# Selective scan blocks: five of eight states with du times B on TensorE, C on GpSimd, and y summed token-major

### Which function is being tuned?

```python
x_dbl = einsum('bkdl,kcd->bkcl', xs, xproj_w)          # xs: 4 orders of the 1024 tokens
dts, Bs, Cs = x_dbl[:, :, :R], x_dbl[:, :, R:R+N], x_dbl[:, :, R+N:]
delta = softplus(einsum('bkrl,kdr->bkdl', dts, dt_w) + dt_b)
A = -exp(A_logs)
# for each token t, in order:
h = exp(d_t[..., None] * A) * h + (d_t * u_t)[..., None] * B_t[:, :, None, :]
y_t = einsum('bkdn,bkn->bkd', h, C_t)
# then
ys = ys + Ds * xs
y = layer_norm(sum of the 4 directions, each put back in token order) * silu(z)
```

### What does the change do?

In each group of eight, states 0, 2, 3, 5, 6 are of kind D and states 1, 4, 7 of kind O.

- O: as before, with two buffers of `db` and `hc` instead of four.
- D: ScalarE writes the exponential to SBUF (`h`, four buffers). TensorE writes du*B into the PSUM pair: du is kept transposed (`duT`, tokens on partitions), and for each chunk of 128 tokens a matmul multiplies it by a diagonal of B. VectorE scans into `h`. GpSimd multiplies `h` by C.
- The diagonals, 8 chunks of 128x128 for each D state of a half, are written by ScalarE (identity scaled by a column of B transposed), beside the steps of the last tile of the half before. They take the room of the B rows of D states, which are no longer loaded.
- y is summed with tokens on partitions: eight transposes of 128x128 per state accumulate in PSUM, three steps behind. Ds*xs comes in by a matmul with a diagonal. Transposing y at the end of the image is gone; between the second and third direction each tile of y is turned (`turn`) through the spare banks.

```diff
+KIND = "DODDODDO"
+BEHIND = 3
@@ gpsimd
+                def times_b(s):
+                    if s >= K * NS * T or KIND[s % NB] != "O":
+                        return
...
+                def step(s):
+                    times_b(s + 2)
+                    if KIND[s % NB] != "D":
+                        return
...
+                    e.wait_ge(scan_done.sem, I.at(scan_done, s + 1))
+                    e.tensor_tensor(out=h_, in0=h_, in1=bc[0:P, 1, n, :], op=ALU.mult).then_inc(mulc_done.sem, 1)
@@ scalar
+                def diagonal(blk, n):
...
+                    for c in range(TOK):
+                        ins = e.activation(bc[:, 0, n, 128 * c:128 * c + 128], ident[:, :], ACT.Identity,
+                                           scale=BT[:, k % 2, c, nh * NB + n:nh * NB + n + 1])
+                    ins.then_inc(diag_made.sem, 1)
...
+                    if KIND[n] == "D":
+                        i = upto("D", s)
+                        to = h[0:P, i % X_SLOTS, :]
+                        if i >= X_SLOTS:
+                            e.wait_ge(summed.sem, I.at(summed, earlier("D", s, X_SLOTS) + 1))
+                    else:
+                        to = bank2(2 * (s % 2), P)
+                        pair_free(e, I, s - 2)
+                    e.activation(to, delta[0:P, tile, :], ACT.Exp, scale=A[0:P, col:col + 1]).then_inc(exp_done.sem, 1)
...
+                        if before[3] == T - 1 and KIND[before[4]] == "D" and blk < K * NH:
+                            diagonal(blk, before[4])
@@ vector
+                    if KIND[n] == "D":
+                        h_ = h[0:P, upto("D", s) % X_SLOTS, :]
+                        e.wait_ge(dbt_done.sem, I.at(dbt_done, upto("D", s + 1)))
+                        e.tensor_tensor_scan(backward(h_, k), backward(h_, k), backward(pair, k), 0.0,
+                                             ALU.mult, ALU.add).then_inc(scan_done.sem, 1)
+                        return
@@ tensor
+                def scaled_b(s):
...
+                    pair_free(e, I, s - 2)
+                    for c in range(TOK):
+                        ins = e.matmul(ps[0:P, 2 * (s % 2) + c // 4, 128 * (c % 4):128 * (c % 4) + 128],
+                                       duT[:, tile, 128 * c:128 * c + P], bc[:, 0, n, 128 * c:128 * c + 128],
+                                       start=True, stop=True)
+                    ins.then_inc(dbt_done.sem, 1)
...
+                    def turned_in(src, fresh, stop):
+                        for c in range(TOK):
+                            ins = e.matmul(ps[:, Y + c // 4, 128 * (c % 4):128 * (c % 4) + P], src(c), ident[0:P, 0:P],
+                                           start=fresh and c % 4 == 0, stop=stop, is_transpose=True,
+                                           skip_group_check=True)
+                        return ins
...
+                def step(s):
+                    scaled_b(s + 1)
+
+                def side_done(s):
+                    sum_up(s - BEHIND)
```

More of the change, by code:

```diff
@@ L26 @@
 MT = MLP // 128
-SLOTS = 4
+X_SLOTS, O_SLOTS = 4, 2
+KIND = "DODDODDO"
+D_N = [n for n, kind in enumerate(KIND) if kind == "D"]
+BEHIND = 3
 XR = 2 * NS + R
@@ L35, with upto, earlier @@
 U_DTB, U_AL, U_DS, U_END = 0, 8, 136, 144
+def upto(kind, s):
+    return s // NB * KIND.count(kind) + KIND[:s % NB].count(kind)
+def earlier(kind, s, back):
+    left = back
+    while s > 0 and left:
+        s -= 1
+        left -= KIND[s % NB] == kind
+    return s if not left else -1
 class Count:
@@ L140, in build @@
         ds_made = count("ds_made")
+        dsd_made = count("dsd_made")
         x_loaded = count("x_loaded", 0, 16, 16)
@@ L230, in side_work, with at_start, scans @@
             for what, *rest, stages in plan.get(p, ()):
-                if what == "next rows" and d + 1 < K:
-                    found += [("rows", d + 1, stage) for stage in stages]
-                elif what != "next rows" and d < K:
+                if what in ("next rows", "next bt") and d + 1 < K:
+                    found += [(what[5:], d + 1, stage) for stage in stages]
+                elif what not in ("next rows", "next bt") and d < K:
                     found += [(what, d, *rest, stage) for stage in stages]
-            return found
-        def scans(T, rows, delta_of, step, evac, ahead=0):
-            do = {"rows": rows, "delta": delta_of}
+            if d == K // 2:
+                for what, tile, stages in (TURN_3 if T == 3 else TURN_2).get(p, ()):
+                    found += [(what, d, tile, stage) for stage in stages]
+            return found
+        def at_start(T, rows, bt, delta_of):
             for stage in [*range(T), 3, 4]:
                 rows(0, stage)
-            for stage in range(6):
+            for stage in range(2):
+                bt(0, stage)
+            for stage in range(7):
                 delta_of(0, 0, stage)
+        def scans(T, step, ahead=0, after=lambda s: None, **do):
             steps = K * NS * T
@@ L250, in scans, with place, unit @@
             for s in range(steps):
-                g, n = s // NB, s % NB
-                if ahead and s + ahead < steps:
+                step(s)
+                if s + ahead < steps:
                     for what, *args in side_work(T, s + ahead):
                         do[what](*args)
[L255 to L262, removed]
+                after(s)
+        def place(T, s):
+            g = s // NB
+            return g, g // (NH * T), g // T % NH, g % T, s % NB
         def count_units(T):
[L267 to L271, removed]
+            number, free, read = {}, {}, [None]
+            def unit(name, reader, count_):
+                free[name] = read[0]
+                read[0] = (reader, count_)
                 number[name] = len(number)
-            scans(T, lambda k, stage: stage or unit(("rows", k)),
-                  lambda k, tile, stage: stage or unit(("delta", k, tile)), lambda *a: None, lambda *a: None)
+            units = dict(rows=lambda k, stage: stage or unit(("rows", k), dts_done, k + 1),
+                         bt=lambda k, stage: stage or unit(("bt", k), bt_done, k + 1),
+                         delta=lambda k, tile, stage: unit(("delta", k, tile), relu_done, k * T + tile + 1)
+                         if stage == 0 else unit(("duT", k, tile), duT_done, k * T + tile + 1) if stage == 6 else None,
+                         turn=lambda k, tile, stage: stage or unit(("turn", tile), turn_done, tile + 1))
+            at_start(T, units["rows"], units["bt"], units["delta"])
+            scans(T, lambda s: None, **units)
             return number, free
@@ new lines, in evac @@
+                def evac(g):
+                    _, k, nh, tile, _ = place(T, g * NB)
+                    to = yT[:, :, 128 * tile:128 * tile + P]
+                    if I.closing and (k, nh) == (K - 1, NH - 1):
+                        to = x_next[:, :, P * tile:P * tile + P]
+                    e.wait_ge(summed.sem, I.at(summed, (g + 1) * NB))
+                    e.activation(to, bank2(Y).rearrange("p (c d) -> p c d", c=TOK)[:, :, 0:P], ACT.Copy)\
+                        .then_inc(y_evac.sem, 1)
@@ L567, in step, with first_delta @@
                     col = (tile * K + DIRS[k]) * NS + nh * NB + n
[L568 to L577, removed]
+                    if KIND[n] == "D":
[7 more added lines that the diff above has]
+                    e.activation(to, delta[0:P, tile, :], ACT.Exp, scale=A[0:P, col:col + 1]).then_inc(exp_done.sem, 1)
+                    if s < ND - 2:
+                        diagonal(0, D_N[s + 2])
+                    if s >= 2:
+                        before = place(T, s - 2)
+                        blk = before[0] // T + 1
+                        if before[3] == T - 1 and KIND[before[4]] == "D" and blk < K * NH:
+                            diagonal(blk, before[4])
+                    if n == 3 and g:
+                        evac(g - 1)
+                def first_delta(k, tile, stage):
+                    if stage == 6:
+                        diagonal(0, D_N[0])
+                        diagonal(0, D_N[1])
+                    delta_of(k, tile, stage)
+                at_start(T, rows, bt, first_delta)
+                scans(T, step, rows=rows, bt=bt, delta=delta_of, turn=turn)
+                evac(K * NH * T - 1)
                 if I.closing:
@@ L612, in layer_start @@
                 e.wait_ge(ds_made.sem, DEPTH + 1 if l is None else l + 1)
-                e.sem_inc(gate_dve.sem, 1)
+                for t in range(T):
+                    ins = e.tensor_scalar(dsd[0:P, t, 0:P], ident[0:P, 0:P], ds_sum[0:P, t:t + 1], None, ALU.mult)
+                ins.then_inc(dsd_made.sem, 1)
             def norm(I, r, src, dst, given, counts, before=None):
@@ L716, in image @@
                     return
-                norm(I, 0, lambda j: ps[:, j, 0:DI], lambda j: yn[:, j, :], turned, range(2, 2 + TOK))
```

(73 more changed lines are left out.)

234 lines of the change are left out of this document (145 added, 89 removed).

### Where does the old version spend its time?

The page is one execution under the profiler, slowest core; times in us unless marked ns, Lnnn a source line. Parts: engine busy times, 40 slices in busy tenths (PEclk is TensorE's granted clock), DMA queues, the critical chain, the costliest instruction groups (busy, mean ns, idle before and its releaser), DMA issues.

```text
span 33721.1 us, 202115 instructions
## 1 busy us (share of the span) xinstructions
PE 22771.8 (68%) x48880; PEld 8702.5 (26%) x48880; DVE 29445.4 (87%) x20391; ACT 12928.8 (38%) x12014; POOL 19838.4 (59%) x8397
## 2 busy tenths in 40 slices
PE   6666666666666666666666666666666666666777
PEld 2222222222222222222222222222222222222222
DVE  8888888888888888888888888998888888888889
ACT  3333333333333333333333333333333333333333
POOL 6655555555555555555555556666655555555566
PEclk9999999999999999999999999999999999999877
DMA  2222222222222222222222222222222222222233
GB/s 94 85 88 88 84 86 88 84 85 88 79 88 86 84 88 84 85 88 79 87 85 84 88 82 85 85 88 88 85 91 88 79 87 87 83 88 85 90 95 94
DMA packets 908570, 2915.36 MB, mean 86 GB/s; under 512 B 90145, under 2 KB 248346, under 8 KB 897734
## 3 DMA queue, kind: packets, MB, share of 16 engines
q1 hardware_dynamic: 906998, 2898.61, 26.2%
HBM read 2760.89 MB, written 140.51 MB: 86 GB/s over the span
## 4 chain that ended last, share of the span: by engine, by line
DVE 51%; issue 24%; PE 17%; POOL 3%; DMA 2%; ACT 2%; DVEq 1%; SPq 1%; POOLq 0%; ACTq 0%
DVE ps L689 42%; PE ps L820 5%; DVE sp_e L677 3%; PE ps L858 2%; PE ps L864 2%; DVE hc L695 2%; POOL db L452 2%; DVE sp_l L681 2%; PE ps L791 1%; PE ps L774 1%; PE ps L802 1%; PE ps L845 1%; PE ps L816 1%; DMA bc<-rows_parked 1%; POOL du L442 1%
## 5 line engine op out<-in xcount | busy, mean ns | idle before, releaser
L452 POOL TENSOR_TENSOR db<-du,bc 128x1024 f32<-128x1024 f32 (+1 forms) x7424 | 17442.1, 2356 | 6375.9 <-DVE ps L689 6318.7
L820 PE MATMUL ps<-hc,ident 128*128 128x512 f32 (+1 forms) x29696 | 15431.3, 651 | 7573.7 <-DVE hc L695 7510.0
L689 DVE TENSOR_TENSOR_SCAN ps<-ps,db 128x1024 f32<-128x1024 f32 (+1 forms) x7424 | 16971.0, 2286 | 371.8 <-POOL db L452 336.1
L569 ACT ACTIVATE ps<-delta,A 128x1024 f32<-128x1024 f32 (+1 forms) x7424 | 8296.9, 1118 | 15285.7 <-DVE hc L695 15125.6
L820 PEld LDWEIGHTS ps<-hc,ident 128*128 128x128 f32 (+1 forms) x29696 | 5447.8, 200 | 17658.8 <-DVE hc L695 12410.0
L695 DVE TENSOR_TENSOR hc<-ps,bc 128x1024 f32<-128x1024 f32 (+1 forms) x7424 | 9085.3, 1224 | 258.4
L437 POOL TENSOR_TENSOR delta<-sp_l,sp_e 128x1024 f32<-128x1024 f32 (+1 forms) x464 | 1087.3, 2343 | 3925.1 <-DVE sp_l L681 3925.1
L816 PE MATMUL ps<-ysb,ident 128*128 128x512 f32 (+1 forms) x3248 | 1976.3, 736 | 1371.7 <-ACT ysb L575 905.9
L430 POOL MEMSET bc<- 128x3468 f32 x36 | 107.6, 2989 | 3510.6 <-PE ps L866 3510.4
L677 DVE SCALAR_TENSOR_TENSOR sp_e<-sp_s,sp_e 128x1024 f32<-128x1024 f32 (+1 forms) x464 | 1081.3, 2330 | 800.7 <-ACT sp_s L557 800.7
L791 PE MATMUL ps<-xc,wxp 128*44 128x512 f32 (+1 forms) x1856 | 1270.5, 821 | 695.9 <-ACT xc L517 687.5
(11 more groups left out here) (70 smaller groups left out, 8846.5 us busy)
## 6 DMA issues: line engine op xcount, KB each, us to landing
bc<-rows_parked SPq DMA_DIRECT2D x4608, 512.0 KB, 4.8
bc<-rows_parked SPq DMA_DIRECT2D x512, 384.0 KB, 4.0
z_parked<-bc SPq DMA_DIRECT2D x36, 1536.0 KB, 5.1
bc<-z_parked SPq DMA_DIRECT2D x36, 1536.0 KB, 8.1
x_between<-bc SPq DMA_DIRECT2D x72, 768.0 KB, 5.7
bc<-x_between SPq DMA_DIRECT2D x40, 768.0 KB, 4.8
x_next<-x_between SPq DMA_DIRECT2D x36, 768.0 KB, 4.8
rows_parked<-bcr SPq DMA_DIRECT2D x160, 128.0 KB, 3.6
```

The lines of the kernel that those rows point to most:

```text
L452: e.tensor_tensor(out=db[0:P, s % SLOTS, :], in0=du[0:P, tile, :], in1=bc[0:P, 0, n, :], op=ALU.mult).then_inc(mul1_done.sem, 1)
L569: e.activation(bank2(2 * (s % 2), P), delta[0:P, tile, :], ACT.Exp, scale=A[0:P, col:col + 1]).then_inc(exp_done.sem, 1)
L689: e.tensor_tensor_scan(backward(a, k), backward(a, k), backward(b_, k), 0.0, ALU.mult, ALU.add).then_inc(scan_done.sem, 1)
L820: ins = e.matmul(ps[0:P, Y + half, :], ident[0:P, 0:P], hc[0:P, s % SLOTS, HALF * half:HALF * half + HALF], start=first_block and n == 0, ...
```

### What were the times without the change?

| | |
|---|---|
| median of 3 runs | 33714.93 us (33712.38 to 33717.32) |
| profiled execution | 33722.94 us, span 33721.1 us |
| VectorE (DVE) busy | 29445.4 us, 87% |
| TensorE (PE) busy | 22771.8 us, 68% |
| GpSimd (POOL) busy | 19838.4 us, 59% |
| ScalarE (ACT) busy | 12928.8 us, 38% |
| chain that ended last | DVE 51%, issue 24%, PE 17%, POOL 3%; its largest line: the scan, L689, 42% |
| granted TensorE clock, mean | 0.912 of full speed |

### Faster or slower?

New time over old: 0.9979, so close to no change.

The changed kernel takes 33643.71 us (median of 16 runs, 33611.96 to 33668.11), the kernel before 33716.74 us beside it. The ratio is 0.9979, 95% interval 0.9971 to 0.9986: 0.2% faster, 0.07 ms, where 3.8 ms had been forecast. Even this small gain is not from the nine blocks: by the traces their last scan step is over 31499.9 us into the span, against 31458.7 before, and what follows, the closing layer above all, takes 2142.1 us in place of 2262.4.

The account below looks back on a forecast made before the run. VectorE was taken to set the pace inside the scans. From 33.7 ms, 5.7 ms of multiplication by C came off and 1.9 ms for waits was given back: 29.9 ms, predicted 29,900 us, range 28,600 to 32,000 us.

Parts of the forecast that it names:

- 5.7 ms leave VectorE: Scans: multiplication by C leaves VectorE in five of eight states, 4640 x 1.224 us = 5.7 ms, all on the path.
- GpSimd keeps up in throughput: GpSimd's multiplications, 2.36 us each, take about 19 us per group of eight, against VectorE's new 22 us.
- The price of TensorE's work: TensorE per group: sums 0.95 us, products 2.0 us per state, about 19 us, with side work 21 us, under VectorE.
- The way to a loss that I had named: Small matmuls at 0.19 us or more, D products over 4 us, groups over 31 us, kernel 34.8 ms; chance of slower 0.09.
- for these waits I give back 2 us of each group: Allowance for VectorE's waits on TensorE's PSUM pairs and ScalarE's diagonals: 2 us per group, 1.9 ms.
- two-pair hand-over: With two PSUM pairs, TensorE's product for a D state can start only when the state two before is done.
- ScalarE's diagonals: ScalarE writes 40 pieces of diagonal, 0.31 us each alone, every third group, bringing it near VectorE's 22 us there.
- a draw: An image's first steps get longer, its end shorter (no final eviction and turn); claimed to cancel out.

Follow-up runs that it names:

- the run after this pair: Kernel after with y's sums two steps behind instead of three (BEHIND = 2), nothing else changed: 31951.1 us.

### Why was the prediction right or wrong?

The forecast was 29,900 us: 5.7 ms taken off VectorE, 1.9 ms given back. Measured were 33,644 us against 33,717. The direction held; the size was out by a factor of fifty.

- **5.7 ms leave VectorE: right.** Its busy time fell by 5.45 ms, from 29445.4 to 23997.4 us.
- **GpSimd keeps up in throughput: right, but throughput was the wrong question.** It is busy 59%, as before; with its share of softplus it had 21.4 us of work a group over six groups in a row (128.13 / 6), not 19, still less than VectorE. But before, it worked up to four buffers ahead. Now its products du*B for the O states (the three of eight that kept them) stand between multiplications that wait for a scan, and behind about 5 us of softplus work. VectorE waits 741 us for them, against 336 us before.
- **The price of TensorE's work: right per operation at full clock, 3 us short per group.** An estimate of 0.12 to 0.14 us an instruction gave 2.0 us for a product and 0.95 us for a sum. At full clock they took 1.95 to 2.05 us and 1.04 to 1.09 us, with the next work begun 0.93 us after the start. But 26 of 120 products in an image took 2.7 to 3.8 us, and TensorE was busy 24.0 us a group (144.03 / 6 over the same six), not 21, as much as VectorE's 23.7. The way to a loss that I had named, products of over 4 us throughout and groups of over 31 us on average, did not come about (and its 34.8 ms did not fit its groups, since 31 us in place of 29.45 in 928 groups add 1.4 ms and make 35.2).
- **The step that failed: "for these waits I give back 2 us of each group".** That term, 1.9 ms, held only the two-pair hand-over and ScalarE's diagonals; waits behind side work were put at nothing. It was 5.6 ms in all, 6 us a group (5.6 ms / 928). The 2 us are what the group with next to no side work shows (23.8 us for 21.6 of VectorE); the groups with side work make the rest. In the two of those six groups that have diagonals ScalarE had 23.4 and 28.0 us of work, not 22, as the copies of the projection or softplus fall there too. VectorE's waits before its scans grew by 5.05 ms: 3.08 ms for TensorE's product, 1.35 + 0.23 ms for ScalarE's exponentials, 0.74 - 0.34 ms more for GpSimd. The other 0.5 ms are longer softplus operations, other waits, and a longer stretch around the scans (in the first image 167.5 us in place of 163.7), where I had put a draw.

**The main cause of the measured outcome: the side work among the steps, in fixed orders that have less slack than before.** Softplus, the projection of the next direction, transposes and diagonals stand in the queues of TensorE, ScalarE and GpSimd ahead of things that the next scan needs. Before, GpSimd and TensorE worked up to four buffers away from VectorE, and side work vanished in that slack. Both kernels, run with the side work among the steps cut to 64 of 1024 columns, show that side work is what takes the gain away; that it does so through queue order and slack is read from the timelines and shown for one order by the run after this pair. So cut, the kernel after took 29.17 ms and the kernel before 32.80 ms, a difference of 3.63 ms, close to the 3.8 ms forecast (0.46 ms of it is VectorE's own work, of which the cut took more from the kernel after); with the side work whole the difference was 0.07 ms. In the trace, a group with next to no side work takes 23.8 us, groups with it 27.6 to 36.5 us. In the kernel before the same groups took 27.7 or 31.2 us.

What one order is worth: with y summed two steps behind in place of three, and nothing else changed, the kernel took 31.95 ms, 1.69 ms less. ScalarE evicts y after the fourth exponential of the next group and cannot write another until the last sum is in; TensorE had that sum queued behind the product for that fourth step, which waits until VectorE has multiplied the second. ScalarE's wait there fell from 5.74 to 1.59 ms. The group with next to no side work gained too, 23.8 to 21.7 us, so a part of this is the 2 us a group that had been given back, and not of what was missing; the group with softplus and diagonals fell from 36.5 to 28.9 us.

Smaller parts. The low clock: filling TensorE's gaps with transposes of zeros brought 11 of 26 slow products of an image back and gained 0.49 ms; all of them might be worth 1.2 ms, an estimate from that rate. The neighbourhood of GpSimd: with its multiplication by C nearly left out, the kernel took 31.87 ms; about 1.05 ms of that gain were shorter waits and 0.7 ms were VectorE's own operations getting faster. With seven eighths of TensorE's product left out the kernel took 31.67 ms, and VectorE still waited 2.0 ms for ScalarE and GpSimd. These parts overlap and do not add up: each engine waits for another around a ring, so that a wait in one place leads to waits in others.

What stays open: how the part that is not order divides between TensorE's sheer load in the heaviest groups (27.3 us busy against VectorE's 21.7) and waits. Cutting the side work takes away both, and a part of the low clock with them. Side work cut and y summed two steps behind were not tried together. What a cheap product at a constant clock would give, with the side work whole, was not tried.

### What carries over to other kernels?

A change that takes work off the pacing engine is worth its busy time only if the others stay far enough away from it: count the buffers between them before and after, and the longest piece of side work that stands in each queue ahead of what the next step needs. Sum each engine by kind of group, not by average: 24 us on one engine against 24 us on another is no reserve. And in a ring of in-order queues, where a wait stands matters as much as its length: one constant moved 1.7 ms here.

### What did the runs show of the hardware?

**TensorE's product at half clock after short gaps.** The same 16 instructions in two places of the kernel after, and the windows over them, where the granted clock is the third column from the right:

```profile
301.35 2.05 PE L966 MATMUL ps<-bc,duT 128*128 128x128 f32 x16 [0.63 <-DVE h L812]
...
308.91 3.64 PE L966 MATMUL ps<-bc,duT 128*128 128x128 f32 x16 [4.64 <-DVE hc L824]
```

```profile
301.35:303.24 1.89, 1.89 (x16) 1.89 (x17) 0.00 (x0) 0.57 (x1) 1.89 (x2) 1.00 1.02 418
308.91:312.35 3.44, 3.44 (x17) 3.44 (x18) 2.14 (x1) 0.00 (x0) 2.09 (x2) 0.53 0.00 0
```

After 0.63 us of idle time the product ran at 2.4 GHz, after 4.64 us nearly all of it at 1.2 GHz. Of the 27 products of the first image that came after 1.9 us or more of idle time, 21 took over 2.6 us; of the other 93, five did. The Trainium skill, "TensorE: Matmul & The Clock Gate", section "Why this matters for your kernels", says that idle gaps between bursts of matmuls put the engine back to the half clock if they are long enough; the trace agrees, with a granted clock of 0.53 behind the gap of 4.64 us. This makes a wait costlier than it looks: TensorE, having waited for VectorE, comes back at half speed, and then VectorE waits for it. And a kernel that leaves TensorE work out can lose a part of its gain by it: with most of the product gone the mean granted clock fell from 0.879 to 0.743.

**VectorE operations on SBUF and GpSimd's hold each other up.** An operation of 1024 columns with two SBUF inputs and SBUF output took 1.27 us alone and 3.37 us when GpSimd was already multiplying; the scan and the multiplication from PSUM kept their 2.28 and 1.22 us. It depends on which of the two begins first, as one place in the kernel after shows:

```profile
425.75 1.20 DVE L798 SCALAR_TENSOR_TENSOR sp_e<-duT,sp_e 128x1024 f32<-128x1024 f32 x1
425.91 3.26 POOL L511 TENSOR_TENSOR h<-h,bc 128x1024 f32<-128x1024 f32 x1 [1.00 <-DVE h L812]
426.87 3.38 DVE L802 SCALAR_TENSOR_TENSOR delta<-du,ln_one,delta 128x1024 f32<-128x1024 f32 x1
```

VectorE's first softplus operation began ahead of GpSimd and kept its 1.20 us; GpSimd's multiplication took 3.26 us in place of 2.41; VectorE's second operation began in the middle of that and ended 1.1 us after it. The Trainium skill, "GPSIMD Engine Reference", section "1. Specifications", says that GpSimd's way to SBUF is shared with VectorE and that they contend when a VectorE instruction has two SBUF inputs; the trace agrees: the median of VectorE's second softplus operation was 3374 ns, and 1340 ns with 15/16 of GpSimd's multiplication by C left out.
